# A graph layer with a mixture of six experts: no preparation behind the last unit, constant products ahead of its third layer, no landing waits on GpSimd

## The diff under test

`units_loop` gets each engine's step in three parts (`head`, `prepare`, `rest`) instead of one. The preparation of unit u stands inside the `If` that asks for unit u, between the head and the rest of unit u-1, so that nothing is prepared for a unit that does not exist: no gather, no weight copies, no transposes, no split. On TensorE the expert number of the third layer is read ahead of the wait for h2, and ahead of the last unit's third layer 18 products of constants go into bank 2, which nobody reads. GpSimd no longer waits for the landing of each scatter behind unit 16.

```diff
--- before.py
+++ after.py
@@ -820,22 +820,33 @@
         def units_loop(engine, step, finish):
 
 
-
-
-            step(0, 0, 1, 0)
-            step(1, 1, 2, 0)
+            head, prepare, rest = step
+
+            def whole(u, X, Z, turn):
+                head(u, X)
+                prepare(u + 1, 1 - X, Z, turn)
+                rest(u, X)
+
+
+            whole(0, 0, 1, 0)
+            whole(1, 1, 2, 0)
             with engine.Fori(0, (UMIN - 2) // 6) as turn:
                 for i in range(2, 8):
-                    step(6 * turn + i, i % 2, (i + 1) % ROWS, 2 * turn + (i + 1) // ROWS)
-            for u in range(2 + (UMIN - 2) // 6 * 6, UMIN):
-                step(u, u % 2, (u + 1) % ROWS, (u + 1) // ROWS)
+                    whole(6 * turn + i, i % 2, (i + 1) % ROWS, 2 * turn + (i + 1) // ROWS)
+            for u in range(2 + (UMIN - 2) // 6 * 6, UMIN - 1):
+                whole(u, u % 2, (u + 1) % ROWS, (u + 1) // ROWS)
+            head(UMIN - 1, (UMIN - 1) % 2)
             many = engine.value_load(used[0:1, 0:1], min_val=UMIN, max_val=UMAX)
             with engine.If(many < UMIN + 1):
-                finish(UMIN - 1, 0)
+                rest(UMIN - 1, (UMIN - 1) % 2)
+                finish(UMIN - 1, (UMIN - 1) % 2)
             for u in range(UMIN, UMAX):
                 with engine.If(many > u):
-                    step(u, u % 2, (u + 1) % ROWS, (u + 1) // ROWS)
+                    prepare(u, u % 2, u % ROWS, u // ROWS)
+                    rest(u - 1, (u - 1) % 2)
+                    head(u, u % 2)
                     with engine.If(many < u + 2):
+                        rest(u, u % 2)
                         finish(u, u % 2)
 
         def after(u, first):
@@ -870,14 +881,16 @@
                 for split, unit_w in ((wh, w12h), (wl, w12l)):
                     sp.dma_start(unit_w[:, X, layer].bitcast(fp32), split[:, bass.ds(e, 1), layer].rearrange("p o k n -> p (o k) n").bitcast(fp32)).then_inc(u_w[layer][X], 16)
 
-            def sp_step(u, X, Z, turn):
-                if not isinstance(u, int) or u < UMAX - 1:
-                    for layer in range(2):
-                        copy_weights(u + 1, 1 - X, layer)
+            def nothing(u, X):
+                pass
+
+            def sp_prepare(u, X, Z, turn):
+                for layer in range(2):
+                    copy_weights(u, X, layer)
 
             for layer in range(2):
                 copy_weights(0, 0, layer)
-            units_loop(sp, sp_step, lambda u, X: None)
+            units_loop(sp, (nothing, sp_prepare, nothing), nothing)
 
 
             sp.wait_ge(t_due, 1)
@@ -939,24 +952,21 @@
 
             for v in range(AHEAD):
                 gather(v)
-            for v in range(AHEAD, UMIN + 1):
+            for v in range(AHEAD, UMIN):
                 scatter(v - AHEAD)
                 gather(v)
             many = gp.value_load(used[0:1, 0:1], min_val=UMIN, max_val=UMAX)
-            for v in range(UMIN + 1, UMIN + AHEAD):
+            for v in range(UMIN, UMIN + AHEAD):
                 scatter(v - AHEAD)
 
-                with gp.If(many > v - 1):
+                with gp.If(many > v):
                     gather(v)
             for v in range(UMIN, UMAX):
                 with gp.If(many > v):
                     scatter(v)
                     if v + AHEAD < UMAX:
-                        with gp.If(many > v + AHEAD - 1):
+                        with gp.If(many > v + AHEAD):
                             gather(v + AHEAD)
-                    gp.wait_ge(u_sc[v % 2], 16 * UT * (v // 2 + 1))
-            for X in range(2):
-                gp.wait_ge(u_sc[X], 16 * UT * ((UMIN + 1 - X) // 2))
 
         @block2.scalar
         def _(act):
@@ -1047,18 +1057,21 @@
                 unit_bias(u, X)
                 high_part(u)
 
-            def act_step(u, X, Z, turn):
+            def act_head(u, X):
                 act.wait_ge(u_bias, u + 1)
                 relu_parts(u, X, 0)
-                if not isinstance(u, int) or u < UMAX - 1:
-                    next_unit(u + 1, 1 - X)
+
+            def act_prepare(u, X, Z, turn):
+                next_unit(u, X)
+
+            def act_rest(u, X):
                 relu_parts(u, X, 1)
 
             act.wait_ge(t_raw, 16 * NRAW)
             act.wait_ge(t_split, NEXP)
             act.wait_ge(t_units, 1)
             next_unit(0, 0)
-            units_loop(act, act_step, lambda u, X: None)
+            units_loop(act, (act_head, act_prepare, act_rest), lambda u, X: None)
 
             act.wait_ge(t_gate, 1)
             for c in range(NB):
@@ -1280,17 +1293,19 @@
                     nc.vector.tensor_tensor(ybuf[:, X, 2 * h:2 * h + n, :], bank[6 + h][:, 0:n * D].rearrange("p (j n) -> p j n", j=n),
                                             b3b[:, bass.ds(e, 1), :].to_broadcast([P, n, D]), ALU.add).then_inc(u_y, 1)
 
-            def dve_step(u, X, Z, turn):
+            def dve_head(u, X):
                 low_part(u, X, 0)
-                more = not isinstance(u, int) or u < UMAX - 1
-                if more:
-                    next_unit(u + 1, 1 - X)
+
+            def dve_prepare(u, X, Z, turn):
+                next_unit(u, X)
+
+            def dve_rest(u, X):
                 if after(u, 1):
                     outputs(u - 1, 1 - X)
                 low_part(u, X, 1)
 
             next_unit(0, 0)
-            units_loop(dve, dve_step, outputs)
+            units_loop(dve, (dve_head, dve_prepare, dve_rest), outputs)
 
             lanes = [P] * (NB - 1) + [LASTP]
             for c, n in enumerate(lanes):
@@ -1375,9 +1390,9 @@
 
             spin = identf[:].bitcast(fp16)
 
-            def idle(count):
+            def idle(count, into=7):
                 for _ in range(count):
-                    nc.tensor.matmul(bank[7][:, 0:2 * P], spin[:, 0:P], spin, start=True, stop=True)
+                    nc.tensor.matmul(bank[into][:, 0:2 * P], spin[:, 0:P], spin, start=True, stop=True)
 
             idle(30)
 
@@ -1407,8 +1422,8 @@
 
             def out_unit(u, X):
 
+                e = expert(u)
                 pe.wait_ge(u_h[1], 2 * u + 2)
-                e = expert(u)
                 if after(u, 1):
 
                     pe.wait_ge(u_y, 2 * u)
@@ -1418,12 +1433,15 @@
                                      [((h2h[:, k, P * j:P * j + P], h2l[:, k, P * j:P * j + P]), (part(wh, e, 2, k, slice(0, D)), part(wl, e, 2, k, slice(0, D)))) for k in range(DH)])
                     last.then_inc(u_l3, 1)
 
-            def pe_step(u, X, Z, turn):
+            def pe_head(u, X):
                 pe.wait_ge(u_w[0][X], 32 * (u // 2) + 32)
                 pe.wait_ge(u_fl, 2 * u + 2)
                 layer_unit(u, X, 0)
-                if not isinstance(u, int) or u < UMAX - 1:
-                    rows_unit(u + 1, Z, turn)
+
+            def pe_prepare(u, X, Z, turn):
+                rows_unit(u, Z, turn)
+
+            def pe_rest(u, X):
                 if after(u, 1):
                     out_unit(u - 1, 1 - X)
                 pe.wait_ge(u_h[0], 2 * u + 2)
@@ -1433,7 +1451,13 @@
             pe.wait_ge(t_units, 1)
             pe.wait_ge(t_split, NEXP)
             rows_unit(0, 0, 0)
-            units_loop(pe, pe_step, out_unit)
+
+            def last_out(u, X):
+
+                idle(18, 2)
+                out_unit(u, X)
+
+            units_loop(pe, (pe_head, pe_prepare, pe_rest), last_out)
 
         ctx5.close()
         ctx3.close()
```

## What the kernel has to compute

```python
rh = relu(f @ router_w1 + router_b1)            # f = layernorm(x), 3125 x 256
top_w, top_i = top_k(softmax(rh @ router_w2 + router_b2), 2)
gate = softmax(top_w)
h1 = relu(f @ expert_w1[e] + expert_b1[e])      # for each expert e, 256 -> 256
h2 = relu(h1 @ expert_w2[e] + expert_b2[e])
y  = h2 @ expert_w3[e] + expert_b3[e]
out = x + gate[:, 0] * y[top_i[:, 0]] + gate[:, 1] * y[top_i[:, 1]]
```

## Where the time went without the edit

| | |
|---|---|
| time, median of 3 runs | 498.51 us (496.75 to 499.38) |
| the profiled execution's own time | 500.03 us |
| its span | 498.2 us |
| busy: PE, DVE, ACT, POOL | 79%, 67%, 58%, 32% |
| first layer of unit 18 (the last one) ends on PE | about 456 us |
| last scatter issued | 472.72 us |
| first load of second outputs issued | 475.31 us |

### Profiler output for the unedited kernel

The page is one execution under the profiler, slowest core; times in us unless marked ns, Lnnn a source line. Parts: engine busy times, 40 slices in busy tenths (PEclk is TensorE's granted clock), DMA queues, the critical chain, the costliest instruction groups (busy, mean ns, idle before and its releaser), DMA issues. The chain is left out here.

```text
span 498.2 us, 9194 instructions
## 1 busy us (share of the span) xinstructions
PE 392.5 (79%) x3015; PEld 329.1 (66%) x3016; DVE 335.5 (67%) x1013; ACT 289.4 (58%) x592; POOL 157.2 (32%) x178
## 2 busy tenths in 40 slices
PE   0027889999999999999468855899999999999300
PEld 0014668777787777778466544688989999999300
DVE  5999987766766866862386859455555555566553
ACT  4599555655655656542187633177657667766813
POOL 1400000000000000000078900647777777776400
PEclk9999999999999999999868875899999999999755
DMA  8705000000000000000148400777677677777878
GB/s 280 161 6 198 0 1 1 2 1 1 2 1 2 1 1 1 0 2 1 48 146 286 158 11 1 224 228 245 224 255 242 221 267 236 244 256 240 296 234 292
DMA packets 39877, 62.50 MB, mean 125 GB/s; under 512 B 9156, under 2 KB 23976, under 8 KB 39703
## 3 DMA queue, kind: packets, MB, share of 16 engines
q1 hardware_dynamic: 33188, 42.43, 25.4%
q0 software_dynamic: 5936, 16.29, 10.9%
q10 hardware_dynamic: 706, 3.20, 1.9%
HBM read 26.37 MB, written 14.56 MB: 82 GB/s over the span
## 5 line engine op out<-in xcount | busy, mean ns | idle before, releaser
L651 PE MATMUL psZ<-C,xs 128*128 128x320 f16 (+1 forms) x1000 | 157.4, 299 | 5.0 <-ACT C L320 4.1
L320 ACT ACTIVATE C<-psC 128x500 f16<-128x500 f32 (+1 forms) x157 | 91.7, 589 | 78.3 <-PE psC L623 76.4
L651 PEld LDWEIGHTS psZ<-C,xs 128*128 128x128 f16 x1000 | 92.5, 99 | 33.2 <-ACT C L320 5.7
L462 DVE TENSOR_TENSOR oh_lo<-iota_h,kT 128x512 f16<-128x512 f16 x157 | 65.7, 419 | 23.0 <-PE psC L623 22.0
L928 POOL DMA_INDIRECT frows<-f_d,gidx_all x60 | 58.0, 966 | 44.1 <-DVE gidx_all L1225 26.1
L902 POOL IOTA lane_i<- 128x128 int32 x1 | 0.2, 234 | 220.3 <-POOLq L717 220.3
L623 PE MATMUL psC<-oh_key,oh_lo 128*128 128x125 f16 x625 | 63.1, 229 | 6.5 <-DVE oh_key L463 6.0
L937 POOL DMA_INDIRECT y_d<-ybuf,sidx_all x57 | 56.8, 996 | 28.1 <-issue 15.5
L463 DVE TENSOR_TENSOR oh_key<-key_no,kT 128x512 f16<-128x512 f16 x157 | 65.5, 417 | 0.0
L623 PEld LDWEIGHTS psC<-oh_key,oh_lo 128*128 128x128 f16 x625 | 47.5, 102 | 21.6 <-DVE oh_key L463 7.6
L1042 ACT ACTIVATE h2h<-bank,b12u 128x384 fp32r<-128x384 f32 x38 | 22.1, 582 | 38.2 <-PE bank L190 37.9
(11 more groups left out here) (236 smaller groups left out, 791.5 us busy)
## 6 DMA issues: line engine op xcount, KB each, us to landing
w12h<-wh SPq DMA_DIRECT2D x40, 256.0 KB
w12l<-wl SPq DMA_DIRECT2D x40, 256.0 KB
wraw<-in_L_ffn_expert_w SPq DMA_DIRECT2D x18, 256.0 KB, 4.3
f_d<-ybuf SPq DMA_DIRECT2D x6, 512.0 KB, 3.3
xx<-in_x ACTq DMA_DIRECT2D x4, 640.0 KB, 7.9
agg<-y_d SPq DMA_DIRECT2D x4, 640.0 KB, 6.8
yrows<-y_d SPq DMA_DIRECT2D x4, 640.0 KB, 6.1
out<-xx SPq DMA_DIRECT2D x4, 640.0 KB
```

The source lines that it names most:

```text
L320: nc.scalar.activation(C[:, g % 2, :, FILL * RW * f:FILL * RW * f + RW * wins].rearrange("p h (j r) -> p h j r", r=RW), psC[fill_no(g, f) ...
L462: nc.vector.tensor_tensor(into[0], nos[0].to_broadcast([P, FILL, runs[0], REP]), lo_.to_broadcast([P, FILL, runs[0], REP]), ALU.is_equal)
L651: ins = nc.tensor.matmul(psZ[h][:, 0:n], xs[:, p, i, P * h:P * h + P], C[:, g % 2, i, 0:n], start=(p == 0 and i == 0), stop=(p == 1 and i ...
```

## Forecast, written ahead of the run

The end was taken to hang on the last unit's chain, then loads, sums and stores mostly at the DMA engines' limit. Savings of 4.5 us less 0.6 for contention: 498.5 - 3.9 = 494.6 us, range 492.4 to 496.9.

## Measured

New time over old: 0.9918, so faster.

| | before | after |
|---|---|---|
| time, median of 22 runs each | 499.26 us (496.75 to 500.94) | 495.68 us (493.01 to 498.41) |
| ratio, 95% interval | | 0.9918 (0.9901 to 0.9935) |
| span of the profiled execution | 498.2 us | 493.5 us |
| first gather of unit 0 (GpSimd) | 313.00 us | 312.30 us |
| from there to the end | 185.2 us | 181.2 us |

The kernel became faster by 0.8%, about 4.1 us by the ratio (the medians differ by 3.6 us). The profiled span is 4.7 us shorter, but 0.7 us of that lies ahead of the first gather, where nothing was changed. This start moved between 311.3 and 314.8 us in the eight traces of this study, so traces are compared by what they took from the first gather on. There is one trace of each kernel.

The account below looks back on a forecast made before the run.

Parts of the forecast that it names:

- two terms of the sum: Last unit: constant products holding full clock for the third layer, 1.6 us; GpSimd no longer standing until the landing, 1.6 us.
- the other two: Last unit: six transposes and their split gone, 0.9 us; expert number read ahead of the wait, 0.4 us.
- the path: End hangs on last unit's third-layer products, bias addition, scatters, landing, then 22.9 us of loads, gated sums and stores.
- The number read ahead: Last unit's third layer, starting 0.84 us after the last h2l: reading the expert number before the wait saves 0.4 us.
- No preparation: Ahead of last products: six transposes (0.66 us) and the split before unit 17's bias addition go, counted as 0.9 us.
- The bridge of constant products: Last third layer: its 18 products, bridged to full clock, take 2.2 us instead of 3.87; 1.6 us saved.
- GpSimd's landing waits: Last scatters: GpSimd stood until the landing at 468.54, the sum's first half ready about 467.9; some 1.6 us more saved.
- The set-off for contention: Last scatter lands among loads issued ahead of it, costing 0.6 us; scatters and loads starting 2 to 3 us earlier clear most.
- The way to a slower time: Mid-unit branch stalls TensorE, clock falls, half-speed products give back about 3.8 us: about 500.6 us; chance of slower 0.04.

## Looking back

### Why the total was right and half of its terms were not

The prediction was 494.6 us, 3.9 us less than before, with a range of 492.4 to 496.9. Measured were 495.68 us beside 499.26, a ratio of 0.9918 (0.9901 to 0.9935), so about 4.1 us. The time lies in the range and the size is right, but by luck: two terms of the sum, 3.2 of its 4.5 us, were worth nothing that can be shown, and the other two brought about three times what was forecast of them.

**Main cause.** The time was won by two parts: TensorE reads the expert number of the third layer ahead of its wait, and no unit is prepared behind the last. The early read alone, put into the kernel before, took 0.9955 of its time and 183.3 us from the first gather to the end instead of 185.2; taken out of the kernel after, it cost 2.5 us by the ratios (0.9969 against 0.9918). With everything but the missing preparation the kernel took 0.9951 and 183.4 us; with it, 0.9918 and 181.2 us. So about 2 us each. Both sizes are about as large as the intervals of the ratios, of which those of the two kernels set against the kernel after touch or overlap its own; the traces, one of each kernel, agree with them.

**The step that failed is the path.** The forecast let the end hang on the last unit's own work: third layer, bias addition, scatters, landing. In the traces the last landing follows the landing of unit 17, which starts a load by SyncE: it came 5.0 to 7.7 us after the issue of that load in seven traces, whether the last scatter was issued 0.5 or 4.1 us behind the load. With and without GpSimd's waits the last scatter was issued 156.3 and 153.6 us after the first gather and landed at 158.8 both times. So work saved in the last unit alone bought nothing, and what brought unit 17 forward counted: its last scatter was issued 149.8 us after the first gather before and 147.1 after. Why the landing came as late as 7.7 us behind the load in one kernel and 5.0 in another is not shown.

- **The number read ahead: 0.4 us forecast, 1.9 to 2.7 us measured.** The step was mis-sized because it was counted once, in the last unit, and it acts all through the loop of units. The profile's page before shows it in its row of weight loads, `wh,h2h` from `wh`: 8.7 us idle, released by "issue", that is by no engine. Without these stops TensorE was 20.00 of 20 us busy in the early units instead of 18.87 to 19.73, and the bias addition of unit 16 started 136.5 to 138.7 us after the first gather in the six kernels that read ahead, 139.3 and 140.6 us in the two that read behind. The gain is capped: GpSimd issues one indirect transfer every 1.28 us, 7.7 us a unit, and in unit 17 the transposes of the faster kernel waited 1.4 us for a gather. With the preparation left in, the gain of the loop was lost again behind unit 17: the transposes of unit 19 waited for their gather, the granted clock fell to 0.50 for about 3 us, and the last h2l ended 0.5 us later than before. Of the 1.9 us that this kernel won, 1.2 us were there at the last landing, because unit 17 was scattered 0.5 us earlier and landed in 4.75 us instead of 5.75; the rest lies in the loads, sums and stores behind it, which took 21.5 to 22.9 us in the eight traces. By the Trainium skill (Perfetto Trace Analysis, Sequencer Loop) a sequencer reads instructions in turn, queues those for the engine, which wait there, and starts control instructions itself. The trace agrees as far as it shows: the same read cost up to 0.4 us of TensorE's time behind the wait, and ahead of it none in the early units.

- **No preparation: 0.9 us forecast, 1.6 (ratios) to 2.2 us (traces) measured.** The six transposes were counted at their duration, 0.66 us in the forecast where the row shows 0.81, and with the splits as 0.9. In the kernel before they ran without a wait at 456.14 us, so that was near for that kernel. But once TensorE is early, the transposes of the unit that does not exist wait for their own gather: in the kernel with the early read alone the second group started only at 456.47 us, after 0.65 us idle, and 0.96 us more passed until the third layer. Two parts of the change thus depend on each other: the first makes the second worth more. From the bias addition of unit 16 to the last landing the three kernels that prepare a unit too many took 23.0, 24.3 and 24.5 us, and four that do not, with all loads in place, 20.5 to 21.4 us. Whether the transposes, the gathers or the copies make the difference was not tried.

- **The bridge of constant products: 1.6 us forecast, nothing measured.** In the kernel before, TensorE was idle for 2.50 us ahead of the last third layer, the granted clock was then 0.57 over its stretch, and its 18 products took 3.87 us. The forecast took this low clock as given and the bridge as its remedy. But with the early read the gap was 1.81 us, and without any bridge the granted clock stayed at 1.00 and the 18 products took 2.16 us; that kernel took 0.9912 (0.9883 to 0.9940) of the time before. With the early read alone in the kernel before it was the same: 1.80 us idle, 1.00, 2.33 us. So there was no low clock to bridge. That the shorter gap is what kept the clock is not shown: in one of these traces the clock fell to 0.50 after two stops of only 0.65 and 0.96 us, and the gap was not varied by itself.

- **GpSimd's landing waits: 1.6 us forecast, 0.4 us by the traces.** Without them the last scatters are issued while unit 17's results are still landing. But SyncE waits for the very same landing to load the last block of first outputs, 565 KB. In the kernel after that load was issued at 464.8 us, ahead of the last scatter at 465.85, whose landing took 5.27 us; with the waits put back it took 2.54 us, and from the last sum to the last landing both kernels took 9.4 us. With the load left out and the scatters issued at the same time the landing took 2.63 us. In one sentence: the scatters were freed into a load that holds them as long as the wait had. The medians of the kernel with the waits put back (0.9951, 0.9923 to 0.9978) allow a larger price, 1.6 us by the middle of the intervals, or none, since they overlap; this is left open. The Trainium skill (DMA: Bandwidth & Descriptors, Queues, rings and completion order) has each DMA engine take packets in turn from all the queues that have work, and the increment that reports a transfer lands "only after every earlier write from that SDMA engine, across its queues". The runs agree with such a coupling of one engine's queue with another's: 5.27 us with the load, 2.63 us without. They do not show which of the two rules is at work.

- **The set-off for contention: 0.6 us forecast, 2.6 us measured (5.27 less 2.63).** The mechanism was named, but its size was put low, in the belief that the loads issued earlier would have gone by. The one that counts cannot go by: it starts only when unit 17 has landed. The first of them did go 9.4 us earlier (458.1 to 448.7 us), as forecast in kind.

- **The way to a slower time** was a branch in the middle of a unit that lets the clock fall. In the kernel after it did not: the clock was granted at 1.00 in each window from 340 to 465 us. Two kernels with the same branches (without the constant products, and without the load) had 0.50 for 3 to 4 us from 439 or 440 us on, right behind the wait for unit 17's gather, and both were no slower than the kernel after.

### What to carry to other kernels

A wait and what stands behind it in the same queue are read together: whatever the sequencer can do ahead of the wait (read a register, form an address) goes ahead of it, and the saving is looked for in every turn of the loop, not only in the place where it was noticed, up to the point where another limit (here the gathers) takes over. A remedy for a low clock is priced last, when the clock is still low after all other parts of the change. And a transfer freed from a wait is worth only what is not released by the same event: look up who else waits for that landing, and what it sends into the queues.

### What was not expected of the hardware

- The granted clock did not go by the length of TensorE's stops alone. After 2.50 us idle it was 0.50 to 0.53 for 3 us; after 1.80 and 1.81 us (two traces) it stayed at 1.00; after 0.65 and 0.96 us, with two transposes between them, it fell to 0.50, while 0.81 and 0.68 us at the same place in another kernel left it at 1.00. The wait for unit 17's gather, 1.3 to 1.4 us and then 0.9 to 1.1 us in four traces, left it at 1.00 in two of them and was followed by 0.50 for 3 to 4 us in the other two.
- The last scatter landed 2.6 us after its issue without the load of 565 KB ahead of it, and 5.3 us after it with the load, although the DMA engines moved almost nothing in the microsecond before the landing (window of the kernel after; DMA share and GB/s are the last two columns):

```profile
470.00:471.00 1.00, 0.00 (x0) 0.00 (x0) 0.00 (x0) 0.49 (x2) 0.00 (x0) 0.50 0.10 29
```
